# Attention score ring with the queries' tile first, a lag of 18, maxima by quarters and the last batch divided on chip

**Trace summary.** The page is one execution under the profiler, slowest core; times in us unless marked ns, Lnnn a source line. Parts: engine busy times, 40 slices in busy tenths (PEclk is TensorE's granted clock), DMA queues, the critical chain, the costliest instruction groups (busy, mean ns, idle before and its releaser), DMA issues. The chain is left out here.

```text
span 1765.5 us, 31679 instructions
## 1 busy us (share of the span) xinstructions
PE 1423.5 (81%) x11904; PEld 623.8 (35%) x11904; DVE 1301.2 (74%) x1964; ACT 1116.2 (63%) x1538; POOL 409.9 (23%) x513
## 2 busy tenths in 40 slices
PE   2569999998597947479999996447999999869894
PEld 1212222223566944112222222311222222357794
DVE  6789999993553237899999992789999999255323
ACT  6428888887342424348888885634888888734341
POOL 3421111110144544400111110251011111014454
PEclk9959999999598977769999998586999999959897
DMA  7521222211023741411222211051122221102375
GB/s 221 196 80 52 67 79 74 71 54 34 7 68 109 220 125 56 177 64 59 75 71 67 76 48 35 10 209 65 58 75 72 67 67 53 36 5 71 116 218 165
DMA packets 101818, 153.17 MB, mean 87 GB/s; under 512 B 22923, under 2 KB 70939, under 8 KB 100818
## 3 DMA queue, kind: packets, MB, share of 16 engines
q1 hardware_dynamic: 96690, 142.89, 26.1%
q0 software_dynamic: 4992, 8.45, 1.4%
HBM read 99.78 MB, written 52.15 MB: 86 GB/s over the span
## 5 line engine op out<-in xcount | busy, mean ns | idle before, releaser
L946 DVE TENSOR_REDUCE maxes<-f_att_ring 128x2 f32<-128x1024 f32 x512 | 603.1, 1219 | 29.3 <-PE f_att_ring L853 20.3
L992 ACT ACTIVATE f_att_probs<-f_att_ring 128x1024 f32<-128x1024 f32 x512 | 518.6, 1036 | 80.1 <-PE f_att_ring L877 72.0
L898 PE MATMUL f_att_ps_o<-f_att_probs,v 128*9 128x256 f32 x4096 | 320.4, 386 | 4.2 <-ACT f_att_probs L992 4.0
L946 DVE TENSOR_REDUCE maxes<-a_att_ring 128x2 f32<-128x1024 f32 x256 | 301.2, 1220 | 13.3 <-PE a_att_ring L853 8.6
L992 ACT ACTIVATE a_att_probs<-a_att_ring 128x1024 f32<-128x1024 f32 x256 | 259.2, 1036 | 38.6 <-PE a_att_ring L877 34.4
L853 PE MATMUL f_att_ring<-k_stack,q_stack 48*128 48x512 bf16 x1024 | 211.1, 411 | 68.3 <-PEq L1490 28.5
L877 PE MATMUL f_att_ring<-q_stack,k_stack 51*128 51x512 bf16 x1024 | 202.9, 393 | 7.2 <-DMA q_stack<-f_att_m_part 6.7
L898 PE MATMUL a_att_ps_o<-a_att_probs,v 128*9 128x256 f32 x2048 | 159.0, 383 | 2.1 <-ACT a_att_probs L992 2.0
L1305 ACT ACTIVATE f_moe_hidden<-f_moe_psh,f_moe_weights 128x256 f32<-128x256 f32 x184 | 76.8, 470 | 126.6 <-PE f_moe_psh L1252 125.7
L853 PE MATMUL a_att_ring<-k_stack,q_stack 48*128 48x512 bf16 x512 | 104.9, 408 | 39.3 <-PEq L450 19.3
L877 PEld LDWEIGHTS f_att_ring<-q_stack,k_stack 51*128 51x128 bf16 x1024 | 49.2, 93 | 223.1 <-DVE maxes L946 133.8
(11 more groups left out here) (181 smaller groups left out, 1677.4 us busy)
## 6 DMA issues: line engine op xcount, KB each, us to landing
f_moe_weights<-in_mlp SPq DMA_DIRECT2D x46, 578.0 KB
q_stack<-q_dram SPq DMA_DIRECT2D x96, 96.0 KB
k_stack<-k_dram SPq DMA_DIRECT2D x96, 96.0 KB
v<-v_dram SPq DMA_DIRECT2D x24, 288.0 KB, 4.2
q_dram<-f_proj_part SPq DMA_DIRECT2D x16, 384.0 KB, 2.8
k_dram<-f_proj_part SPq DMA_DIRECT2D x16, 384.0 KB, 2.6
q_stack<-q_dram SPq DMA_DIRECT2D x96, 64.0 KB
k_stack<-k_dram SPq DMA_DIRECT2D x96, 64.0 KB
```

What stands on the lines that cost most here:

```text
L898: last = pe.matmul(ps_o[32 * g:32 * g + VW, j % 2, q], v_sb[b % 2][:, kt, 4 * j + g, :], probs[:, (8 * j + 2 * kt + g // 2) % PROBS, g % 2 ...
L946: dve.tensor_reduce(by_pair[:, half, :, c], ring_slot("queries", r * UNITS + w), AX.X, ALU.max).then_inc(q_maxed, 1)
L992: act.activation(probs[:, v % PROBS], ring_slot("keys", b * UNITS + v), ACT.Exp, scale=SCALE).then_inc(exp_done, 1)
```

**Starting point.**

| what | us |
|---|---|
| median of 3 runs (lowest, highest) | 1765.11 (1763.04, 1767.78) |
| the profiled execution: own time, span | 1767.56, 1765.5 |
| busy in the span: PE, DVE, ACT, POOL | 1423.5, 1301.2, 1116.2, 409.9 |
| first attention: start of the first reduce | 90.85 |
| first attention: start of the reduces that overlap with exponentials | 119.76 |
| first attention, 122 to 250 (128.0): busy PE, DVE, ACT, POOL | 124.35, 122.63, 111.85, 13.12 |
| first attention, 407 to 430 (23.0), keys alone: busy PE, DVE, ACT, POOL | 20.92, 0.55, 22.63, 2.72 |

**Computes.**

```python
q, k, v = jnp.split(xn @ Wqkv + bqkv, 3, axis=-1)      # (8, 512, 128) each, to (8, 512, 16, 8)
scores = jnp.einsum('bqhd,bkhd->bhqk', q, k) / jnp.sqrt(8.0)
attn = jax.nn.softmax(scores, axis=-1)
ctx = jnp.einsum('bhqk,bkhd->bqhd', attn, v).reshape(8, 512, 128)
x = x + ctx @ Wo + bo
```

**Change tried.**

1. In every unit TensorE multiplies the query tile before the key tile, and the slots of the ring are handed out in that order.
2. The lag between query and key tile of a unit is 18 instead of 24. Maxima go through the chain in quarters of a batch (8 units) instead of halves, and the DMAs that put them into the operand are issued by GpSimd instead of SyncE.
3. The last batch is not sent through DRAM: a product with a matrix of marks spreads the denominators over the partitions, VectorE inverts and multiplies them in place for each group of four heads, and four products with the output weights laid out by group (zero rows elsewhere, loaded at the start by eight DMAs behind a GpSimd memset) are accumulated.
4. The other batches' regrouping, division and storing are placed elsewhere in the queues of SyncE, GpSimd and VectorE.

```diff
-def attend(k, loads, stores, w_out, bias, dst, name):
+def attend(k, loads, stores, w_out, w_groups, bias, dst, name):
...
-    HM = MAXES // 2
+    QUARTERS = 4
+    QU = UNITS // QUARTERS
+    HM = MAXES // QUARTERS
...
-    LAG = 24
+    LAG = 18
...
+    DEN_STEPS = [(BATCH - 1) * UNITS + LAG + v for v in (16, 22, 30)]
     ring_order = []
     for step in range(BATCH * UNITS + LAG):
+        if step < BATCH * UNITS:
+            ring_order.append(("queries", step))
         if step >= LAG:
             ring_order.append(("keys", step - LAG))
-        if step < BATCH * UNITS:
-            ring_order.append(("queries", step))
     ring_place = {tile: n for n, tile in enumerate(ring_order)}
 
...
-        def load_max(sp, b, half):
-
-            sp.wait_ge(m_split, 2 * b + half + 1)
-            for m in range(2):
-                at = m * ROW_TILE + MAX_ROW
-                sp.dma_start(k.q_stack[b % 2][at:at + PARTS, half * PAIRS // 2:(half + 1) * PAIRS // 2, :],
-                             m_part[m * MR // 2:(m + 1) * MR // 2, half, :]).then_inc(m_loaded[half], 16)
...
-                if r >= 1:
-                    load_max(sp, r - 1, 1)
-                if r >= 2:
-                    regroup(sp, r - 1)
                 if 1 <= r < BATCH:
                     sp.wait_ge(v_loaded, 16 * r)
                     if r >= 2:
                         sp.wait_ge(pv_done, BLOCKS // 2 * (r - 1))
                     load_v(k, sp, r, r % 2, v_loaded)
                 if r < BATCH - 1:
+                    sp.wait_ge(loaded[0], 16 * STACK_LOADS * (r + 1))
                     if r >= 1:
                         sp.wait_ge(k_scored, UNITS * (r - 1) + UNITS // 2)
-                    else:
-                        sp.wait_ge(loaded[0], 16 * STACK_LOADS)
                     load_stack(sp, r + 1, 0)
-                if r < BATCH:
-                    load_max(sp, r, 0)
                 if r >= 2:
                     spread(sp, r - 1)
+                if 1 <= r < BATCH:
+                    store_outputs(sp, r)
                 if r < BATCH - 1:
+                    sp.wait_ge(loaded[1], 16 * STACK_LOADS * (r + 1))
                     if r >= 1:
                         sp.wait_ge(k_scored, UNITS * r)
-                    else:
-                        sp.wait_ge(loaded[1], 16 * STACK_LOADS)
                     load_stack(sp, r + 1, 1)
                 if 1 <= r < BATCH:
-                    store_outputs(sp, r)
-
-            store_outputs(sp, BATCH)
-            sp.wait_ge(o_stored, 16 * 4 * BATCH)
-            sp.wait_ge(o_free, BATCH)
-            for j in range(GROUPS):
-                heads = slice(32 * j, 32 * j + 32)
-                sp.dma_start(o_den[heads, :], o_rows[j, :, DH:, :].to_broadcast([4, DH, SEQ])
-                             ).then_inc(d_spread, 16)
-                sp.dma_start(o_num[heads, :], o_rows[j, :, 0:DH, :]).then_inc(n_loaded, 16)
+                    regroup(sp, r)
 
...
-            def turn_maxes(b, half):
-
-                pe.wait_ge(m_repeated, 2 * b + half + 1)
-                moved = GROUPS * (b - 1) + 2 if half == 0 else GROUPS * b
-                if moved > 0:
-                    pe.wait_ge(o_moved, moved)
-                pe.transpose(ps_o[0:MR, 1, 0:P], m_thrice[:], k.ident[:]).then_inc(m_turned, 1)
+            def turn_maxes(idx):
+
+                pe.wait_ge(m_repeated, idx + 1)
+                if idx > 2:
+                    pe.wait_ge(o_moved, idx - 2)
+                pe.transpose(ps_o[0:MR, (idx + 1) % 2, 0:P], m_thrice[:], k.ident[:]).then_inc(m_turned, 1)
...
-                if v == 0:
-                    pe.wait_ge(m_loaded[0], 16 * 2 * (b + 1))
-                if v == UNITS // 2:
-                    pe.wait_ge(m_loaded[1], 16 * 2 * (b + 1))
+                if v % QU == 0:
+                    pe.wait_ge(m_loaded[v // QU], 16 * 2 * (b + 1))
...
-                    if j == 1:
-                        pe.wait_ge(m_moved, 2 * b + 2)
-                    if j == 3 and b < BATCH - 1:
-                        pe.wait_ge(m_moved, 2 * b + 3)
+                    if b == BATCH - 1 and j >= 2:
+                        pe.wait_ge(g_inverted, j - 1)
+                    pe.wait_ge(m_moved, min(GROUPS * b + j + 2, QUARTERS * BATCH))
...
+            def spread_den(j, out):
+
+                pe.wait_ge(o_moved, GROUPS * (BATCH - 1) + j + 1)
+                pe.wait_ge(m_moved, QUARTERS * BATCH)
+                pe.matmul(out, k.den_marks[:], o_sb[:, j, :], start=True, stop=True).then_inc(g_spread, 1)
+
             for r in range(BATCH + 1):
                 for w, two in units_of(r):
+                    if r < BATCH:
+                        score_queries(r, w)
                     if two and two[0] < BATCH:
                         score_keys(*two)
-                    if r < BATCH:
-                        score_queries(r, w)
                     if two:
                         n = two[0] * BLOCKS + two[1] - PV_LAG
                         if 0 <= n < BATCH * BLOCKS:
                             apply_v(*divmod(n, BLOCKS))
-                    if r >= 1 and w == 1:
-                        turn_maxes(r - 1, 1)
-                    if r < BATCH and w == UNITS // 2 + 1:
-                        turn_maxes(r, 0)
+                    if r * UNITS + w in DEN_STEPS:
+                        j = DEN_STEPS.index(r * UNITS + w)
+                        spread_den(j, ps_o[:, j % 2])
+                    turned = (r * UNITS + w) // QU - 1
+                    if w % QU == 1 and 0 <= turned < QUARTERS * BATCH:
+                        turn_maxes(turned)
 
             pe.wait_ge(q_maxed, UNITS * BATCH)
             pe.wait_ge(exp_done, UNITS * BATCH)
-            for b in range(BATCH):
-                if b < BATCH - 1:
-                    pe.wait_ge(o_free, b + 2)
-                else:
-                    pe.wait_ge(last_divided, 1)
-                if b >= 6:
-                    pe.wait_ge(out_added, b - 5)
+            pe.wait_ge(g_inverted, GROUPS - 1)
+            def project_outputs(b):
+
+                pe.wait_ge(o_free, b + 2)
+                if b >= 3:
+                    pe.wait_ge(out_added, b - 2)
                 for t in range(TPB):
                     at = b * SEQ + t * P
-                    last = pe.matmul(ring[:, b % 6 // 2, b % 2, t * P:(t + 1) * P], k.x_feat[:, at:at + P],
+                    last = pe.matmul(out_bank(b)[:, t * P:(t + 1) * P], k.x_feat[:, at:at + P],
                                      w_out, start=True, stop=True)
                 last.then_inc(out_multiplied, 1)
...
+            for b in range(BATCH - 3):
+                if b == 2:
+                    spread_den(GROUPS - 1, ps_o[:, 1])
+                project_outputs(b)
+            for j in range(GROUPS):
+                pe.wait_ge(g_divided, j + 1)
+                for t in range(TPB):
+                    last = pe.matmul(ring[:, t // 2, t % 2, 0:P], o_sb[:, j, t * P:(t + 1) * P],
+                                     w_groups[:, j, :], start=(j == 0), stop=(j == GROUPS - 1))
+            last.then_inc(out_multiplied, 1)
+            for b in range(BATCH - 3, BATCH - 1):
+                project_outputs(b)
...
+            def divide_group(j, spread_out):
+
+                dve.wait_ge(g_spread, j + 1)
+                dve.reciprocal(inverse[:, j % 2], spread_out).then_inc(g_inverted, 1)
+                dve.wait_ge(g_inverted, j + 1)
+                dve.tensor_tensor(o_sb[:, j, :], o_sb[:, j, :], inverse[:, j % 2],
+                                  ALU.mult).then_inc(g_divided, 1)
...
                                           ALU.max).then_inc(q_maxed, 1)
-                    if r >= 2 and w == 12:
+                    if r >= 2 and w == 6:
                         dve.wait_ge(d_loaded, 16 * GROUPS * (r - 1))
                         dve.reciprocal(den[:], den[:]).then_inc(d_inverted, 1)
+                    if r * UNITS + w in DEN_STEPS:
+                        j = DEN_STEPS.index(r * UNITS + w)
+                        divide_group(j, ps_o[:, j % 2])
...
+            for n, b in enumerate((*range(BATCH - 3), BATCH - 1, BATCH - 3, BATCH - 2)):
+                if n == 2:
+                    divide_group(GROUPS - 1, ps_o[:, 1])
+                d = dst[:, b * TPB:(b + 1) * TPB, :]
+                dve.wait_ge(out_multiplied, n + 1)
                 if b == BATCH - 1:
-                    dve.wait_ge(d_spread, 16 * (BATCH - 1 + GROUPS))
-                    dve.reciprocal(o_den[:], o_den[:]).then_inc(d_inverted, 1)
-                    dve.wait_ge(d_inverted, BATCH)
-                    dve.wait_ge(n_loaded, 16 * GROUPS * BATCH)
-                    dve.tensor_tensor(k.x_feat[:, (BATCH - 1) * SEQ:], o_num[:], o_den[:],
-                                      ALU.mult).then_inc(last_divided, 1)
-                d = dst[:, b * TPB:(b + 1) * TPB, :].rearrange("p t d -> p (t d)")
-                dve.wait_ge(out_multiplied, b + 1)
```

(108 more changed lines are left out.)

**Forecast.** The prediction took a cycle through the ring of three score tiles to bound the overlapped units. Per attention, +22.5 us there against -8.5 (head), -4 (tail) and -7 (last batch) gave +3, +9 in all: 1774 us, range 1748 to 1796.

**After the run.** New time over old: 1.0145, so slower.

The kernel with the change takes 1790.95 us (median of 4 runs, 1790.33 to 1792.90) against 1764.57 us (1763.04 to 1767.78): a ratio of 1.0145, 95% interval 1.0132 to 1.0159, 26.4 us slower. The spans of the two profiled executions, 1788.1 and 1765.5 us, differ by 22.6 us.

What follows compares the result with a forecast made beforehand.

Steps and rivals of the forecast that it cites:

- The cycle through the ring: In the overlapped units, a two-unit cycle through three score tiles, where a reduce of 1.22 us replaces an exponential of 1.02.
- the turn of the new cycle: Overlapped units in the new order: 0.87, 0.43 and the reduce of 1.22 make 2.52 us for two units, 1.26 each.
- The extras of the overlapped units: In the overlapped units, two more transposes per batch and the small reciprocals add some 9 us per attention.
- The stage before: The 232 overlapped units of an attention in the kernel before, put at 286.5 us.
- Queries alone: Head of each attention, 1.13 us a unit: 18 units take 20.3 us instead of 28.9 with its wait, -8.5.
- Keys alone: Tail of each attention: loses six units of 0.93 us, gains three spreading matmuls and a 3.35 us wait, net -4.
- The last batch on chip: End of each attention: no more trip through DRAM, one reciprocal stays in the chain, -7 us.
- The sum: Net of all terms: +3 us per attention, +9 in all, 1774 us; slower had chance 0.58.
- The other side: Reduces and products slip past each other, overlapped units keep 1.20 us: about 11.5 us gained per attention, 1731 us; faster 0.27.

**Why the prediction had the sign right and the size wrong.**

The main cause of the slowdown is the new order of the two score products. With it undone and everything else of the change kept, the kernel takes 1741.6 us, 49 us less than with it; with nothing but it done to the old kernel, the time rises to 1814.9 us, a ratio of 1.0265. Below, a query tile is a tile of scores that VectorE reduces to maxima, a key tile one of which ScalarE takes the exponential, and a unit is one of each; all of them go through one ring of three slots.

- **The cycle through the ring.** The prediction took the units to be bound by a cycle over two units in which the exponential (1.02 us) is replaced by the reduce (1.22 us). That held. In the old order, by the timeline, a query tile takes the slot of the previous key tile and waits for its exponential: 1.02 + 0.06 + 0.87 + 0.43 = 2.38 us for two units. In the new order a key tile takes the slot of the previous query tile and waits for its reduce. The runs bear out the reduce's place: leaving 48 of each 512 keys out of the maxima shortened it by 0.097 us and took 0.051 us off a unit in the new order and 0.00 off the 2.38 us for two units in the old one, where the reduce is not in the cycle. No run changed the length of the exponential.
- **The step that failed: the turn of the new cycle was sized 0.07 us too short.** The prediction summed 0.87 + 0.43 + 1.22 = 2.52 us, 1.26 a unit. The trace has 2.59 us, 1.295 a unit. What it left out is the 0.06 us from the end of the reduce to the start of the product that it releases (384.31 and 384.37 us in the changed kernel). The same gap stood in the old cycle: exponential, 0.87 and 0.43 are 2.32 us, while its turn, read from start to start, was 2.38. The other 0.01 us is rounding. Over 238 units and three attentions 0.035 us are 25 us. The Trainium skill, Perfetto Trace Analysis, section Per-instruction lifecycle, says that the propagation of a semaphore lies outside the windows that the profiler reports. The 0.06 us, which no instruction's window covers, agree with it.
- **The extras of the overlapped units.** What the stage takes beyond its turns, transposes and small reciprocals, was put at 9 us an attention; 315.5 - 238 x 1.295 leaves 7.3. The old kernel had 13.3 (289.4 - 232 x 1.19), so the order costs more in the turns, 32.1 us an attention, and 6.0 of it come back here. The runs tie that to the order and not to the finer chain of maxima: with the order put back 12.5 us are left over (298.1 - 238 x 1.20), with nothing but the order changed 4.7 (305.1 - 232 x 1.295). Why the new order leaves less over is not shown. The stage before was put at 286.5 us from the first attention alone; over the three it is 289.4. The two differences, 1.7 and 2.9 us, took back 4.6 of the 8.3 us that the turn was short of (238 x 0.035), and the stage grew by 26.1 us instead of 22.5. That the stage came out this near is in part luck.
- **Queries alone.** Six units fewer and no wait for the first maxima were to give 8.5 us an attention. Measured 7.8: from the first reduce to the first exponential 20.7 us instead of 28.5.
- **Keys alone.** A gain of 4 us was forecast, 1.9 came. Six exponentials of 0.93 us fewer are 5.6 us; the forecast took off 1.6 for the products that spread the denominators and for the wait for the accumulator's bank, and 3.7 went. Each spreading product holds TensorE for 1.10 us in the timeline, and the product with v then waits 1.59 us for the reciprocal. ScalarE, busy in all of the 23.5 us before, now stands idle for 3.0 us of this stage in the mean of the three attentions.
- **The last batch on chip.** A gain of 7 us was forecast, 8.2 came: from the last exponential to the last addition 13.9 us instead of 22.2, since the last batch no longer waits for a DMA.
- **The sum.** The forecast was +3 us an attention and 1774 us; measured +8.2 and 1790.95. It was the difference of two large terms, +22.5 and -19.5 us, so an error of 3% in the turn (2.52 for 2.59) made a multiple of the net. All of the change but the order was worth a ratio of 0.9845 (0.9809 to 0.9881): 1741.6 us are 23 us below the 1764.57 of the kernel before, and 27 below the 1768.53 of its executions beside that run. The order took back 49.
- **The other side.** The way to a faster kernel that the prediction named, 1731 us if units kept 1.20 us, would have needed a cycle that the reduce is not in. The kernel with everything but the new order is that one, and it took 1741.6 us, at 1.253 us a unit.

Not tried: a fourth slot in the ring. By the alternating order each tile would then take the slot of a tile of its own kind, two units back. The Trainium skill, PSUM — Partial Sum Buffer, section Specifications (TRN2), gives eight banks of 2 KiB a partition. By the kernel's own tensors the ring has six of them and the accumulators two, so that a fourth slot would have to take the accumulators' banks, and no run here has another split.

**What to carry to other kernels.**

Where two streams share a ring with an odd number of slots, write down for each tile whose reader frees its slot, and add up the whole loop from reader to reader: the reader's duration, the gap to the product that it releases, the distance to the next product of the other kind, and that to its reader. With three slots and two alternating streams one reader stands in that loop and the other does not; here the choice of the longer one cost 16 to 17 us of some 290 in a stage with the same instructions. Size such a loop from start to start in a trace, not from durations, because a gap of 0.06 us in every turn adds up to 21 us over the 357 turns of 714 units. And do not take an engine that is 96% busy, as VectorE was before (122.63 of 128 us), for the limit before its instruction has been shortened once: 8% off the reduce left the old kernel's time where it was.

**What the runs showed of the hardware.**

- VectorE was busy 122.63 of the 128.0 us from 122 to 250 us before, 96%, and its reduce could become 8% shorter (1220 to 1123 ns) without any change of the time (ratio 0.9996, 0.9978 to 1.0013).
- In the tail of the changed kernel the wait of 1.59 us was followed in the first attention by TensorE at a lower granted clock: 0.68 in the stretch from 436 to 438 us and 0.73 from 438 to 442, means over time at the half level (1.2 GHz) and the full one (2.4 GHz), and a key pair took 0.60 us instead of 0.39. From 433 to 435 us, in the wait, it was still 1.00. That tail took 22.7 us. In the second attention the same wait was followed by a clock of 1.00, and the tail took 21.2 us.
- The first spreading product, 128x512 in f32 with a 128x128 operand (two instructions in the trace), keeps TensorE busy for 1.10 us, nearly three times as long as a pair of score products in bf16 (0.39 us).
